# Cross attention in two layers on one core: four pairs of exponential tiles joined by the queue, chunk outputs copied by VectorE

## The chip, the cores and the metric

One core of a Trainium2 chip runs one program. The metric is device time in microseconds, measured on the chip. Three runs of the kernel before took 2210.05 us at the median (2208.82 to 2220.13). A trace belongs to one further execution, the profiled one.

## What is computed

The reference takes `x` of 2 x 1024 x 512 and a context of 2 x 2048 x 256, both f32, and applies four blocks, each with a residual:

```
x = x + _L0_xattn_ref(_layernorm(x, axis=-1), ctx_512, ...)
x = x + _L0_ffn_ref(_layernorm(x, axis=-1), ...)
x = x + _L1_xattn_ref(_layernorm(x, axis=-1), ctx_512, ctx_512, ...)
x = x + _L1_ffn_ref(_layernorm(x, axis=-1), ...)
```

The first block has 16 heads of 32 channels, and adds causal self attention over 1024 tokens to cross attention over 2048 context positions, each with its own softmax, before one output projection. The second is one expert of a feed-forward layer (GELU, 2048 wide) times a router probability. The third is cross attention with 16 heads over the same 2048 positions. The fourth is an int8-quantised product. The change lies in the attention of the first and the third block:

```
att = jnp.einsum('bhqd,bhkd->bhqk', q, k) * scale
y = jnp.einsum('bhqk,bhkd->bhqd', jax.nn.softmax(att, axis=-1), v)
```

## The kernel before, in words

Both attentions are made by one function, `attention` (L802), run as stage `att0` (first layer, cross and self) and stage `att1` (second layer, cross alone). Its unit of work is one group of four heads of one batch: 8 cross units in each stage, and in `att0` a causal unit after each cross unit. A unit has two chunks of 512 queries. A chunk of a cross unit has 16 steps, one for each tile of 128 keys, numbered m = 0 to 15 in this text; causal chunks have 4 and 8 steps. So `att1` is 16 chunks of 16 steps, and `att0` has 16 cross chunks and 16 causal ones.

One step makes one exponential tile: 128 keys x 4 heads x 512 queries in f32, 1 MB. The engines share it so:

- TensorE (L977 to L1059) makes the scores in PSUM, `sc`, in two parts of two heads each (`scores`, L979, the matmuls at L995), two and a half steps ahead of the rest; there is room for three parts. Then it multiplies the finished exponentials with the values into `po` (`values`, L1003, L1013), summed over the chunk's steps. `po` is a single PSUM bank, so the first values matmuls of a chunk wait for `o_copied`: the chunk before must have been copied out (L1010). TensorE also sums over keys for the denominators, with a matrix of ones into `pden`: once per chunk from the accumulated tile `acc` (`denominators`, L1027, L1036), in two halves of 256 queries at steps 6 and 8 of the next chunk, where that next chunk is a cross one; and for tiles whose adder is "pe", straight from the exponential tile (`sum_of_tile`, L1017, L1024), in two halves two steps apart.
- ScalarE (L1061) makes the exponentials, two instructions a step (L1081). After step 1 of the next chunk it copies the finished chunk's `po` to SBUF, `o` (`copy_output`, L1063, L1067).
- VectorE (L1101) adds the other exponential tiles into `acc` (`add`, L1103, L1124), two instructions a tile. Between these it turns the denominators over and inverts them (L1131, L1135, L1140), multiplies the output (`finish`, L1148) and splits the result into a high and a low f16 part (L1168, L1175).
- The queue of GpSimd (L1087) joins pairs of tiles: an accumulating DMA adds the first tile of a pair ("moved") onto the second ("late") in SBUF (L1093), as soon as TensorE has used the second. VectorE adds the second tile seven steps later (PAIR_LATER), for both. Between joins GpSimd splits pieces of later weights, for a few of the chunks.
- SyncE loads keys, queries and values of the unit after next, two steps after a unit ends in `att1`, and stores results.

Which adder a tile has is decided at L817 to L823 by the pairs that `attention` is called with and by PE_SUMS (L39). Chunks that another chunk of a cross unit follows ("ahead", L818), 23 in all (8 in `att0`, 15 in `att1`), have the pairs (2, 3), (7, 8), (12, 13), and tile 11 goes to TensorE. Tile 0 is taken along by the addition of tile 1. This leaves VectorE tiles 1, 4, 5, 6, 9, 10, 14, 15 and the second tiles 3, 8, 13: 11 tiles. The last cross chunks of each unit of `att0` and the last of `att1` have two pairs and two tiles for TensorE (PE_SUMS_LAST).

The order on each engine is the program's. `schedule` (L896) puts the finishing steps of a chunk behind steps of the next one by the LAG tables (L46, L47): where the next chunk is a cross one, the turning of the denominators comes after step 9, the inversion after 10, the spreading after 11, the multiplication after 12, the splits after 14 and 15. VectorE's loop (L1179) at step i adds tile i if it is VectorE's, then the second tile that falls due, then does what `schedule` has for i:

```
for i in range(S):
    if steps[i][5] == "dve":
        add(i)
    if i in late_at:
        add(late_at[i])
    at(i)
rest()
```

Exponential tiles live in a ring of five buffers (depth), pairs in buffers of their own, one for each pair of a chunk (L867, L886); ScalarE waits for whoever frees the buffer (L1073 to L1079).

Of the kernel before, what the change touches and what calls it, by code (L numbers as in the profile page):

```python
# [35 lines left out]
BOUND_MAX = 40.0  # L36
EPS = 1e-5
INT8_MAX, ROUND = 127.0, 1.5 * 2.0 ** 23
PE_SUMS, PE_SUMS_LAST = (11,), (10, 13)  # L39
PAIR_LATER = 7  # L40
HALVES = [slice(0, CH // 2), slice(CH // 2, CH)]
HALF_LATER = 2
PE_SUMS_CAUSAL = (3,)
# [758 lines left out]
def attention(nc, name, const, scr, units, loaded, slots, depth, pairs, pairs_last, spare=(), product=None, io=None, opening=None):  # L802
# [5 lines left out]
    with Stage(nc, name) as s:  # L808
        segments = list(dict.fromkeys(seg for seg, _ in units))
        uses = [[x for x, _ in units[:w]].count(seg) for w, (seg, _) in enumerate(units)]  # L810
        chunks, steps, ends = [], [], []
        for w, (seg, _) in enumerate(units):
            for qc in range(QC):
                kts = range(4 * qc + 4) if seg.causal else range(seg.kt)
                for m, kt in enumerate(kts):
                    cut = max(0, kt - 4 * qc) * P if seg.causal else 0
                    masked = seg.causal and kt >= 4 * qc  # L817
                    ahead = qc + 1 < QC or w + 1 < len(units) and not units[w + 1][0].causal  # L818
                    joined = () if seg.causal else pairs if ahead else pairs_last
                    direct_sums = PE_SUMS_CAUSAL if seg.causal else PE_SUMS if ahead else PE_SUMS_LAST  # L820
                    adder = "pe" if m in direct_sums and len(kts) > 4 and cut == 0 else "dve"
                    adder = "moved" if m in [a for a, _ in joined] else "late" if m in [b for _, b in joined] else adder
                    adder = adder if m else "none"  # L823
                    steps.append((w, len(chunks), kt, cut, masked, adder, m == 0, m == len(kts) - 1))
                chunks.append((w, qc, len(steps) - len(kts), len(steps)))
            ends.append(len(steps))
# [9 lines left out]
        stores = lambda w: sum(seg.final for seg, _ in units[:w + 1])  # L836
        direct = lambda c: [t for t in range(chunks[c][2], chunks[c][3]) if steps[t][5] == "pe"]
        halved = lambda c: c + 1 < NC and not unit(c + 1).causal
        sums_at = {}
        for t in range(S):  # L840
            if steps[t][5] == "pe":
# [6 lines left out]
        for t in range(S + PAIR_LATER):  # L848
            if t < S and steps[t][5] == "dve":
                turn[t] = len(turn) + 1  # L850
            if t in late_at:
                turn[late_at[t]] = len(turn) + 1
        slot, before, holder, in_ring, pair_of, pair_use, pair_uses = [], [], {}, 0, {}, {}, [0] * len(pairs)
        for t in range(S):
            if steps[t][5] == "moved":
                pair_of[t] = pair_of[t + 1] = sum(pair_uses) % len(pairs)
                pair_uses[pair_of[t]] += 1
                pair_use[t] = pair_use[t + 1] = pair_uses[pair_of[t]]
            if steps[t][5] in ("moved", "late"):
                k = depth + 2 * pair_of[t] + (steps[t][5] == "late")  # L860
            else:
                k, in_ring = in_ring % depth, in_ring + 1
            slot.append(k)
            before.append(holder.get(k))
            holder[k] = t

        own = depth + 2 * len(pairs) - len(spare)  # L867
        pt = s.sb("pt", [P, own, HPG, CH], F32)
        acc = s.sb("acc", [P, 2, HPG, CH], F32)
        o = s.sb("o", [P, 2, CH], F32)  # L870
# [12 lines left out]
        o_copied, den_done, den_read, inv_done, rcp_done, fin_done = s.sems("o_copied den_done den_read inv_done rcp_done fin_done")  # L883
        y_full, yh_done, y_done = s.sems("y_full yh_done y_done")
        stored = [s.sem(f"stored{k}") for k in range(slots // QC)]
        paired = [s.sem(f"paired{k}") for k in range(len(pairs))]  # L886

        def exps(i):

# [34 lines left out]
        with nc.Block() as block:  # L924
# [136 lines left out]
            @block.scalar  # L1061
            def _(act):
                def copy_output(c):  # L1063
                    act.wait_ge(pv_done, chunks[c][3])
                    if c >= 2:
                        act.wait_ge(fin_done, c - 1)
                    act.activation(o[:, c % 2, :], po[:], ACT.Copy).then_inc(o_copied, 1)  # L1067
# [34 lines left out]
            def _(dve):  # L1102
                def add(i):  # L1103
# [15 lines left out]
                    for pair in range(2):  # L1119
# [3 lines left out]
                            dve.wait_ge(add_done, 2 * (turn[i] - 2) + pair + 1)  # L1123
                        dve.tensor_tensor(a[:, heads, cut:CH], other[:, heads, cut:CH], p[:, heads, cut:CH], ALU.add).then_inc(add_done, 1)  # L1124

                def turn_denominators(c):

                    dve.wait_ge(den_done, c + 1)
                    if c:
                        dve.wait_ge(fin_done, c)  # L1130
                    dve.transpose(den[:], pden[:]).then_inc(den_read, 1)  # L1131
# [38 lines left out]
                def low_part(c):  # L1170
                    if not unit(c).final:
# [2 lines left out]
                    dve.wait_ge(yh_done, k + 1)  # L1174
                    dve.tensor_tensor(yl[:, k % slots, :], t_out[:, k % slots, :], yh[:, k % slots, :], ALU.subtract).then_inc(y_done, 1)  # L1175

                at, rest = schedule([(turn_denominators, lag(*LAG_TURNED)), (invert, lag(*LAG_INVERTED)), (spread, lag(*LAG_SPREAD)),
                                     (finish, lag(*LAG_SCALED)), (whole, lag(*LAG_WHOLE)), (high_part, lag(*LAG_HIGH)), (low_part, lag(*LAG_LOW))])
                for i in range(S):  # L1179
                    if steps[i][5] == "dve":  # L1180
# [966 lines left out]
def two_layers(nc: bass.Bass, io, out: bass.AP):  # L2147
# [12 lines left out]
    with Stage(nc, "const") as s:  # L2160
# [29 lines left out]
        with Stage(nc, "keys0") as s:  # L2190
# [6 lines left out]
            project_tokens(nc, io, scr, const, segments, first_units)  # L2197
            exact_shifts(nc, "exa0", const, scr, T, own, True, 0, [first_units[1]])
            exact_shifts(nc, "exa1", const, scr, TC, ctx0, False, 1, [first_units[0]])
            attention(nc, "att0", const, scr, [(seg, n) for k, n in enumerate(order) for seg in (segments[k % 2], segments[2])], [segments[0], segments[2]], 2, 5, ((2, 3), (7, 8), (12, 13)), ((2, 3), (6, 7)),  # L2200
                      io=io, opening=Opening(s, memory))
        clear_semaphores(nc)
        with Stage(nc, "keys1") as s:
# [4 lines left out]
            exact_shifts(nc, "exa2", const, scr, TC, ctx1, False, 2, [(segments[0], 0)])  # L2208
            product.place(segments[0])
            attention(nc, "att1", const, scr, [(segments[(b * HG + g) % 2], g * B + b) for b in range(B) for g in range(HG)], [segments[0]], 2, 5,  # L2210
                      ((2, 3), (7, 8), (12, 13)), ((2, 3), (6, 7)), (), product, io)
            quantised_product(nc, io, scr, const, product, out)


# [21 lines left out]
```

## Time and profile before

| | |
|---|---|
| median of 3 runs | 2210.05 us (2208.82 to 2220.13) |
| the profiled execution | 2208.39 us, its span 2206.7 us |
| TensorE matmuls busy | 2042.9 us, 93% |
| VectorE busy | 1561.4 us, 71% |
| ScalarE busy | 1395.4 us, 63% |
| GpSimd busy | 359.7 us, 16% |
| mean granted TensorE clock | 0.974 |

The span runs from the first to the last instruction; busy times are unions of the engine's instructions. Stage `att0` runs from about 434 to 1120 us, `att1` from about 1604 to 2100 us; between them lies the feed-forward layer, and behind them the quantised product. Busy instructions of one engine overlap a little at their ends, so a sequence's length is best read from the starts.

### The profile page before, as it was taken

Reading aid. Unit: us, or ns where it says so; the run is one execution under the profiler, and the core shown is the slowest. Engines: PE = TensorE matmul, PEld = TensorE weight load, DVE = VectorE, ACT = ScalarE, POOL = GpSimd, SP = SyncE. Lnnn points to the kernel's source line nnn. Section 1 sums busy time; section 2 is a strip of 40 time slices with the busy share of each in tenths; the row PEclk is TensorE's granted clock in tenths of the full one; section 3 lists DMA queues with packets and bytes.
Section 4 is the critical chain, followed back from the end, with each engine's and each line's share of the span. In section 5 each row is a group of like instructions: output and inputs, shape, how many; then the busy total and the mean of one; then the engine's idle time right before and its main releaser. Section 6 shows DMA issues by size and latency. Waiting matters only on the chain. (4 is left out here: it accounts for less than half of the span.)

```text
span 2206.7 us, 49715 instructions
## 1 busy us (share of the span) xinstructions
PE 2042.9 (93%) x21372; PEld 858.4 (39%) x21372; DVE 1561.4 (71%) x1901; ACT 1395.4 (63%) x1660; POOL 359.7 (16%) x354
## 2 busy tenths in 40 slices
PE   6997899799999999999969999999799999999986
PEld 2443344334434434434334444444333333333332
DVE  4555654288988988989966343432369999999967
ACT  3222322299999898998834222222199999999925
POOL 2323222100000000000303020201012330000004
PEclk9999899899999999999979999999899999999988
DMA  4655536463575666657434101030177777778631
GB/s 158 202 194 191 168 116 174 131 130 86 123 159 126 131 145 133 138 128 186 97 92 139 56 21 58 20 82 20 39 160 176 170 169 167 162 163 175 147 124 76
DMA packets 170841, 283.02 MB, mean 128 GB/s; under 512 B 19113, under 2 KB 121969, under 8 KB 158450
## 3 DMA queue, kind: packets, MB, share of 16 engines
q1 hardware_dynamic: 158082, 188.50, 30.1%
q0 software_dynamic: 12528, 91.23, 20.6%
q8 instruction: 171, 2.80, 0.5%
q14 instruction: 60, 0.49, 0.1%
HBM read 116.89 MB, written 71.50 MB: 85 GB/s over the span
## 5 line engine op out<-in xcount | busy, mean ns | idle before, releaser
L1081 ACT ACTIVATE att_pt<-att_sc 128x1024 f32<-128x1024 f32 (+1 forms) x1216 | 1093.7, 1061 | 39.3 <-PE att_sc L999 14.8
L1124 DVE TENSOR_TENSOR att_acc<-att_acc,att_pt 128x1024 f32<-128x1024 f32 (+2 forms) x752 | 840.3, 1176 | 91.5 <-ACT att_pt L1081 81.5
L995 PE MATMUL att_sc<-const_shared_q,const_shared_k 97*32 97x512 f16 x4096 | 284.2, 385 | 23.6 <-PEq L388 17.4
L995 PE MATMUL att_sc<-keys_ctx_q,keys_ctx_k 97*32 97x512 f16 x4096 | 281.2, 380 | 7.3 <-ACT att_pt L1081 7.0
L1013 PE MATMUL att_po<-att_pt,keys_ctx_v 128*32 128x512 f32 x2048 | 265.5, 595 | 0.0
L1013 PE MATMUL att_po<-att_pt,const_shared_v 128*32 128x512 f32 x2048 | 264.8, 593 | 0.0
L1093 POOL DMA_DIRECT2D att_pt<-att_pt x87 | 76.2, 876 | 1024.8 <-PE att_po L1013 1024.8
L995 PEld LDWEIGHTS att_sc<-const_shared_q,const_shared_k 97*32 97x32 f16 x4096 | 97.9, 96 | 263.8 <-issue 134.0
L995 PEld LDWEIGHTS att_sc<-keys_ctx_q,keys_ctx_k 97*32 97x32 f16 x4096 | 98.5, 96 | 244.6 <-issue 120.4
L1124 DVE TENSOR_TENSOR att_acc<-att_pt 128x1024 f32<-128x1024 f32 (+1 forms) x96 | 108.7, 1174 | 27.5 <-ACT att_pt L1081 24.8
L1665 DVE TENSOR_TENSOR ffn_htl<-ffn_h,ffn_hth 128x512 f16<-128x512 f32 x64 | 47.6, 748 | 97.2 <-POOL ffn_hth L1594 97.2
L1513 ACT ACTIVATE ffn_h<-ffn_main,ffn_b 128x512 f32<-128x512 f32 x64 | 44.0, 687 | 92.5 <-PE ffn_main L164 84.4
L995 PE MATMUL att_sc<-keys_own_q,keys_own_k 97*32 97x512 f16 (+3 forms) x1536 | 98.4, 327 | 3.0 <-issue 2.8
L162 PE MATMUL ffn_main<-ffn_w2h,ffn_hth 128*128 128x512 f16 x256 | 97.8, 382 | 2.8 <-DVE ffn_htl L1665 2.0
L163 PE MATMUL ffn_main<-ffn_xtl,ffn_w1h 128*128 128x512 f16 x256 | 98.0, 383 | 0.0
L162 PE MATMUL ffn_main<-ffn_xth,ffn_w1h 128*128 128x512 f16 x256 | 98.0, 383 | 0.0
L164 PE MATMUL ffn_main<-ffn_xth,ffn_w1l 128*128 128x512 f16 x256 | 97.8, 382 | 0.0
L163 PE MATMUL ffn_main<-ffn_w2l,ffn_hth 128*128 128x512 f16 x256 | 97.8, 382 | 0.0
L164 PE MATMUL ffn_main<-ffn_w2h,ffn_htl 128*128 128x512 f16 x256 | 97.6, 381 | 0.0
L1670 DVE SCALAR_TENSOR_TENSOR ffn_tmp<-ffn_main,ffn_b 128x512 f32<-128x512 f32 x16 | 11.1, 692 | 122.3 <-PE ffn_main L164 122.3
L1594 POOL CAST ffn_hth<-ffn_h 128x512 f16<-128x512 f32 x64 | 47.6, 747 | 287.6 <-ACT ffn_h L1513 287.2
L332 POOL TENSOR_TENSOR ctx_sq<-ctx_kh 128x512 bf16<-128x512 f16 x64 | 65.5, 1039 | 135.8 <-ACT ctx_kh L321 135.8
(260 smaller groups left out, 2901.5 us busy)
## 6 DMA issues: line engine op xcount, KB each, us to landing
att_pt<-att_pt POOLq DMA_DIRECT2D x87, 1024.0 KB, 8.4
VC<-ctx_v SPq DMA_DIRECT2D x16, 1024.0 KB, 4.2
KH<-ctx_kh SPq DMA_DIRECT2D x16, 512.0 KB, 3.0
KL<-ctx_kl SPq DMA_DIRECT2D x16, 512.0 KB, 4.0
const_shared_v<-VC SPq DMA_DIRECT2D x8, 1024.0 KB, 8.0
keys_ctx_v<-VC SPq DMA_DIRECT2D x8, 1024.0 KB, 8.6
const_shared_k<-KH SPq DMA_DIRECT2D x16, 384.0 KB, 10.5
keys_ctx_k<-KH SPq DMA_DIRECT2D x16, 384.0 KB, 9.2
```

What stands on the lines that cost most here:

```text
L162: pe.matmul(out, lh(k), rh(k), start=k == 0, stop=False)
L163: pe.matmul(out, lh(k), rl(k), start=False, stop=False)
L164: mm = pe.matmul(out, ll(k), rh(k), start=False, stop=k == n - 1)
L332: pool.tensor_tensor(sq[:, z, j, :], kh[:, z, j, :], kh[:, z, j, :], ALU.mult).then_inc(sq_done, 1)
L995: mm = pe.matmul(sc[keys, 2 * (u % SLOTS) + h, cut:CH], seg.k[0:SK, kt // TT, head, kt % TT * P + band * D:kt % TT * P + (band + 1) * D], ...
L1013: mm = pe.matmul(po[part, cut:CH], seg.v[:, kt, part], exps(i)[:, h, cut:CH], start=first, stop=last, skip_group_check=True)
L1081: act.activation(exps(i)[:, 2 * pair:2 * pair + 2, cut:CH], sc[:, 2 * (u % SLOTS):2 * (u % SLOTS) + 2, cut:CH], ACT.Exp, scale=EXP_SCALE). ...
L1093: pool.dma_start(out=exps(t), in_=exps(t - 1), accum_op=ALU.add).then_inc(paired[pair_of[t]], 16)
L1124: dve.tensor_tensor(a[:, heads, cut:CH], other[:, heads, cut:CH], p[:, heads, cut:CH], ALU.add).then_inc(add_done, 1)
L1513: act.activation(h32[:, j % 2, :], bank, ACT.Gelu, bias=b1[:, j:j + 1], scale=1.0 / WS).then_inc(free["f"], 1)
L1594: pool.tensor_copy(ht[0][:, j, :], h32[:, j % 2, :]).then_inc(hh_done, 1)
L1665: dve.tensor_tensor(ht[1][:, j, :], h32[:, j % 2, :], ht[0][:, j, :], ALU.subtract).then_inc(hl_done, 1)
```

## The change

- PE_SUMS goes: in the 23 chunks that a cross chunk follows, TensorE sums no tile alone.
- These chunks have four pairs, (2, 3), (5, 6), (8, 9) and (12, 13). VectorE keeps 1, 4, 7, 10, 11, 14, 15 and the second tiles 3, 6, 9, 13: again 11 tiles.
- The pair buffers stay three (PAIR_BUFFERS) and go round over the four pairs.
- In the same 23 chunks (`by_vector`) the output is copied by VectorE, in a function `copy_output` of its own, scheduled with lag 0: at step 0 of the next chunk, behind the additions of that step. ScalarE's `copy_output` returns at once for them.

```
-PE_SUMS, PE_SUMS_LAST = (11,), (10, 13)
+PE_SUMS_LAST, PAIR_BUFFERS = (10, 13), 3
...
-                    direct_sums = PE_SUMS_CAUSAL if seg.causal else PE_SUMS if ahead else PE_SUMS_LAST
+                    direct_sums = PE_SUMS_CAUSAL if seg.causal else () if ahead else PE_SUMS_LAST
...
+        by_vector = lambda c: halved(c) and not unit(c).causal
...
-                pair_of[t] = pair_of[t + 1] = sum(pair_uses) % len(pairs)
+                pair_of[t] = pair_of[t + 1] = sum(pair_uses) % PAIR_BUFFERS
...
-        own = depth + 2 * len(pairs) - len(spare)
+        own = depth + 2 * PAIR_BUFFERS - len(spare)
...
                 def copy_output(c):
+                    if by_vector(c):
+                        return
                     act.wait_ge(pv_done, chunks[c][3])
...
+                def copy_output(c):
+                    if not by_vector(c):
+                        return
+                    dve.wait_ge(pv_done, chunks[c][3])
+                    if c >= 2:
+                        dve.wait_ge(fin_done, c - 1)
+                    dve.tensor_copy(o[:, c % 2, :], po[:]).then_inc(o_copied, 1)
+
...
-                at, rest = schedule([(turn_denominators, lag(*LAG_TURNED)), (invert, lag(*LAG_INVERTED)), (spread, lag(*LAG_SPREAD)),
+                at, rest = schedule([(copy_output, lag(0, 0, 0)), (turn_denominators, lag(*LAG_TURNED)), (invert, lag(*LAG_INVERTED)), (spread, lag(*LAG_SPREAD)),
...
-            attention(nc, "att0", const, scr, [(seg, n) for k, n in enumerate(order) for seg in (segments[k % 2], segments[2])], [segments[0], segments[2]], 2, 5, ((2, 3), (7, 8), (12, 13)), ((2, 3), (6, 7)),
+            attention(nc, "att0", const, scr, [(seg, n) for k, n in enumerate(order) for seg in (segments[k % 2], segments[2])], [segments[0], segments[2]], 2, 5, ((2, 3), (5, 6), (8, 9), (12, 13)), ((2, 3), (6, 7)),
...
-                      ((2, 3), (7, 8), (12, 13)), ((2, 3), (6, 7)), (), product, io)
+                      ((2, 3), (5, 6), (8, 9), (12, 13)), ((2, 3), (6, 7)), (), product, io)
```

Two places show how the instructions move. The first is VectorE in `att1`, from the turning of one chunk's denominators (STREAM_TRANSPOSE of `att1_pden`) to that of the next. Additions that start a chunk read two exponential tiles (`att1_acc<-att1_pt`), the others read `att1_acc`. Before:

```order
L1131 STREAM_TRANSPOSE att1_den<-att1_pden 128x512
L1124 TENSOR_TENSOR att1_acc<-att1_acc,att1_pt 128x1024 x4
L1135 RECIPROCAL att1_inv<-att1_den 128x16
L1140 STREAM_TRANSPOSE att1_den<-att1_inv 128x512
L1148 TENSOR_TENSOR att1_t_out<-att1_o,att1_den 128x512
L1124 TENSOR_TENSOR att1_acc<-att1_acc,att1_pt 128x1024 x2
L1168 CAST att1_yh<-att1_t_out 128x512
L1124 TENSOR_TENSOR att1_acc<-att1_acc,att1_pt 128x1024 x4
L1175 TENSOR_TENSOR att1_yl<-att1_t_out,att1_yh 128x512
L1124 TENSOR_TENSOR att1_acc<-att1_pt 128x1024 x2
L1124 TENSOR_TENSOR att1_acc<-att1_acc,att1_pt 128x1024 x10
```

And in the changed kernel, for the same stretch:

```order
L1142 STREAM_TRANSPOSE att1_den<-att1_pden 128x512
L1127 TENSOR_TENSOR att1_acc<-att1_acc,att1_pt 128x1024 x4
L1146 RECIPROCAL att1_inv<-att1_den 128x16
L1127 TENSOR_TENSOR att1_acc<-att1_acc,att1_pt 128x1024 x2
L1151 STREAM_TRANSPOSE att1_den<-att1_inv 128x512
L1159 TENSOR_TENSOR att1_t_out<-att1_o,att1_den 128x512
L1127 TENSOR_TENSOR att1_acc<-att1_acc,att1_pt 128x1024 x4
L1179 CAST att1_yh<-att1_t_out 128x512
L1127 TENSOR_TENSOR att1_acc<-att1_acc,att1_pt 128x1024 x2
L1186 TENSOR_TENSOR att1_yl<-att1_t_out,att1_yh 128x512
L1127 TENSOR_TENSOR att1_acc<-att1_acc,att1_pt 128x1024 x2
L1135 COPY att1_o<-att1_po 128x512
```

Behind the copy come two additions that start the next chunk and six others. Between the transposition and the chunk's end there were five tiles (ten additions) and are now seven; between the chunk's start and the transposition there were six and are now four; the copy is the last of the row.

The second place is ScalarE in `att0`, at the end of the first chunk of a cross unit. `att0_sc` holds the scores; the instruction of 128x2x384 belongs to the causal unit that follows. Before:

```order
L1067 ACTIVATE att0_o<-att0_po 128x512
L1081 ACTIVATE att0_pt<-att0_sc 128x1024 x32
L1067 ACTIVATE att0_o<-att0_po 128x512
L1081 ACTIVATE att0_pt<-att0_sc 128x1024 x30
L1081 ACTIVATE att0_pt<-att0_sc 128x2x384 x2
```

In the changed kernel:

```order
L1084 ACTIVATE att0_pt<-att0_sc 128x1024 x4
L1070 ACTIVATE att0_o<-att0_po 128x512
L1084 ACTIVATE att0_pt<-att0_sc 128x1024 x62
L1084 ACTIVATE att0_pt<-att0_sc 128x2x384 x2
L1070 ACTIVATE att0_o<-att0_po 128x512
```

The copy between the two cross chunks is gone from ScalarE, and 62 exponentials stand together; the copies of the chunks that a causal one follows stay where they were.

## Rows read from the trace of the kernel before

**Rows 1.** The page: busy times of the engines, and the costliest group of instructions.
```profile
PE 2042.9 (93%) x21372; PEld 858.4 (39%) x21372; DVE 1561.4 (71%) x1901; ACT 1395.4 (63%) x1660; POOL 359.7 (16%) x354
...
L1081 ACT ACTIVATE att_pt<-att_sc 128x1024 f32<-128x1024 f32 (+1 forms) x1216 | 1093.7, 1061 | 39.3 <-PE att_sc L999 14.8
```

**Rows 2.** Windows, one chunk of the second stage: stretch, length, busy times, clock, DMA.
```profile
1668.50:1699.00 30.50, 30.17 (x424) 10.96 (x420) 30.30 (x29) 30.19 (x34) 6.86 (x6) 1.00 0.94 206
```

**Rows 3.** Timeline of ScalarE, second stage: start, length, instruction, idle before.
```profile
1760.13 0.60 ACT L1067 ACTIVATE att_o<-att_po 128x512 f32<-128x512 f32 x1 [0.19 <-PE att_po L1013]
...
1760.63 16.60 ACT L1081 ACTIVATE att_pt<-att_sc 128x1024 f32<-128x1024 f32 x18
...
1790.60 0.60 ACT L1067 ACTIVATE att_o<-att_po 128x512 f32<-128x512 f32 x1 [0.19 <-PE att_po L1013]
```

**Rows 4.** Timeline of VectorE over the same chunk.
```profile
1766.55 11.44 DVE L1124 TENSOR_TENSOR att_acc<-att_acc,att_pt 128x1024 f32<-128x1024 f32 x10
1777.91 0.71 DVE L1131 STREAM_TRANSPOSE att_den<-att_pden 128x512 f32<-128x512 f32 x1
1778.54 6.05 DVE L1124 TENSOR_TENSOR att_acc<-att_acc,att_pt 128x1024 f32<-128x1024 f32 x4
...
1788.42 0.42 DVE L1168 CAST att_yh<-att_t_out 128x512 f16<-128x512 f32 x1
1788.76 4.62 DVE L1124 TENSOR_TENSOR att_acc<-att_acc,att_pt 128x1024 f32<-128x1024 f32 x4
...
1793.90 1.22 DVE L1124 TENSOR_TENSOR att_acc<-att_pt 128x1024 f32<-128x1024 f32 x1
```

**Rows 5.** Timeline of TensorE around the second half of the denominators.
```profile
1775.68 0.60 PE L995 MATMUL att_sc<-const_shared_q,const_shared_k 97*32 97x512 f16 x8
1776.11 0.60 PE L1036 MATMUL att_pden<-att_acc,const_ones 128*32 128x256 f32 x8
1776.54 1.03 PE L1013 MATMUL att_po<-att_pt,const_shared_v 128*32 128x512 f32 x8
1777.40 0.82 PE L995 MATMUL att_sc<-const_shared_q,const_shared_k 97*32 97x512 f16 x12
```

**Rows 6.** DMA issues of 1768.10, alone, and of 1798.56, among loads: KB, us to landing.
```profile
att_pt<-att_pt POOLq DMA_DIRECT2D x1, 1024.0 KB, 7.0
...
att_pt<-att_pt POOLq DMA_DIRECT2D x1, 1024.0 KB, 13.4
```

**Rows 7.** DMA queues in 1799.5 to 1804.4, then in 1791.0 to 1851.8.
```profile
q1 hardware_dynamic: 673, 1.17, 81.9%
q0 software_dynamic: 9, 0.07, 7.2%
...
q0 software_dynamic: 861, 6.27, 50.7%
q1 hardware_dynamic: 3578, 3.94, 25.7%
```

**Rows 8.** Timeline of GpSimd: the issue of a join in the chunk of rows 3.
```profile
1768.10 0.86 POOL L1093 DMA_DIRECT2D att_pt<-att_pt  x1 [10.28 <-PE att_po L1013]
```

**Rows 9.** Waits of ScalarE in 455 to 1100: total us, times, longest.
```profile
ACT att_pt L1081 <- PE att_sc L999: 13.3, 22, 1.1
...
ACT att_pt L1081 <- PE att_po L1013: 10.1, 15, 0.9
```

**Rows 10.** Timeline of TensorE: first instructions after two stops.
```profile
1075.98 1.08 PE L1036 MATMUL att_pden<-att_acc,const_ones 128*32 128x256 f32 x8 [2.75 <-DVE att_acc L1124]
...
1574.61 1.76 PE L1395 MATMUL ffn_side<-const_ident,ffn_xn 128*128 128x128 f32 x7 [5.43 <-DVE ffn_xn L196]
```

**Rows 11.** Windows behind these stops; the clock is the last figure but two.
```profile
1076.00:1079.20 3.20, 3.20 (x24) 1.09 (x28) 3.20 (x3) 0.00 (x0) 0.00 (x0) 0.52 0.02 5
...
1574.00:1584.30 10.30, 7.67 (x25) 4.31 (x26) 3.33 (x6) 2.39 (x4) 0.00 (x0) 0.50 0.00 0
```

More of the change, by code:

```diff
@@ L852, in attention @@
                 turn[late_at[t]] = len(turn) + 1
-        slot, before, holder, in_ring, pair_of, pair_use, pair_uses = [], [], {}, 0, {}, {}, [0] * len(pairs)
+        slot, before, holder, in_ring, pair_of, pair_use, pair_uses = [], [], {}, 0, {}, {}, [0] * PAIR_BUFFERS
         for t in range(S):
             if steps[t][5] == "moved":
-                pair_of[t] = pair_of[t + 1] = sum(pair_uses) % len(pairs)
+                pair_of[t] = pair_of[t + 1] = sum(pair_uses) % PAIR_BUFFERS
                 pair_uses[pair_of[t]] += 1
@@ L885, in attention @@
         stored = [s.sem(f"stored{k}") for k in range(slots // QC)]
-        paired = [s.sem(f"paired{k}") for k in range(len(pairs))]
+        paired = [s.sem(f"paired{k}") for k in range(PAIR_BUFFERS)]
         def exps(i):
```

## The prediction, made before the changed kernel ran

> **What bounds the kernel now.** I read the page's busy line first, then the two attention stages by windows, then one chunk of the second stage engine by engine. The busy line [rows 1] has TensorE at 93% of a 2206.7 us span, and that invites one to count TensorE's work. A window as long as one chunk [rows 2] says otherwise: of 30.5 us, TensorE, ScalarE and VectorE are each busy for 30.2 to 30.3. So the question is not which engine is relieved, but which of the three is waited for at each chunk's end. ScalarE's timeline [rows 3] gives the period: its copies of the output stand at 1760.13 and 1790.60, 30.47 us apart. It pauses 0.19 us for TensorE before each copy, the copy takes 0.60, and 18 exponentials in 16.60 us give (16.60 - 1.06) / 17 = 0.91 us each (one lasts 1.06 [rows 1]), so 32 take 29.1. The rest is the copy and short stops where TensorE inserted a half sum. VectorE [rows 4] runs well behind ScalarE: at 1790.60 it is still in its last four additions (two tiles, to 1793.4), and only at 1793.90 does it start on tile 1 of the next chunk, whose exponentials ScalarE ended before 1790.60. Today nobody waits for that lag, since ScalarE copies the output.
>
> **The change, part by part.** 23 chunks change: 8 in the first stage, 15 in the second.
>
> *TensorE* loses two blocks of sums per chunk, 0.43 us each (eight matmuls of this form at 1776.11 are followed 0.43 later by the values' [rows 5]): 23 x 0.86 = 20 us of work. *ScalarE* loses 23 copies of 0.60, 14 us. What these are worth depends on who is late next.
>
> *VectorE* keeps 11 tiles of additions per chunk (8 direct and 3 joined before, 7 and 4 now) and gets the copy. No row shows it copying this PSUM tile to f32. Nearest above is its transposition of a PSUM tile of the same size, 0.63 us to the next start [rows 4]; nearest below its cast from SBUF, 0.34. I take 0.63, by the same source; the ends move the total by under 7 us. In sum VectorE has 22 x 1.135 (ten in 11.44, the last reaching 0.09 over the next start [rows 4]) = 25.0 us, 3.2 us of small operations (below) and the copy, 28.8 us: less than a 29.1 us chunk. The average fits.
>
> The order does not. VectorE obeys its program order, and the copy stands behind tiles 10, 3, 11, 6, 14, 15 and 9. Start from the point that ties it: its transposition L1131 needs TensorE's second half of the denominators, done at 1776.71 [rows 5]. In the new order only tiles 1, 4, 13 and 7 lie before it (9.1 us in some 15), so VectorE is free and waits there: start 1776.8. Today it is 15.99 us from that transposition to the next chunk's tile 1 (1777.91 to 1793.90 [rows 4]), with five tiles and all the small operations; 6.05 - 4.62 = 1.43 of it is waiting, since one group of four additions took so much more than the other. That leaves 14.56: five tiles x 2.27 and 3.2 of small work. The new order has the same small work and two tiles more: 14.56 + 2 x 2.27 = 19.1 us. The copy would start at 1795.9 and end at 1796.5, where ScalarE's ends at 1791.2 now: **5.3 us late.** Behind it TensorE stands: its values matmuls of the next chunk wait for o_copied, po has one buffer, and the later scores are queued behind them in order. ScalarE lives on the scores already made, about three exponentials, then stops.
>
> The period, from copy end to copy end: today 1760.73 to 1776.11 is 15.4 us to the denominators' second half. With three exponentials already ahead, the one that waits for the first new scores starts about 0.86 + 0.43 + 0.3 = 1.6 us after the copy, where today it starts at 1760.63 + 3 x 0.91 = 2.6 after it, so 1.0 us is won: 14.4. Then 0.6 for the matmuls and 0.1 to VectorE, 19.1, and the copy 0.6: **34.8 us against 30.47, +4.3.** The savings on TensorE and ScalarE are inside this figure: both become idle time. The first stage mixes these chunks with causal ones, but its changed chunk has the same VectorE order, and ScalarE's longest waits there are for TensorE [rows 9], none for VectorE, so nothing there takes the delay back. 23 x 4.3 = **99 us.**
>
> *Queue and DMA.* 23 more joins. POOL is busy 16% [rows 1], and its 0.86 us issues [rows 8] cost nothing there; were POOL busy with a split piece when a join falls due, tile 6 would come later by what is left of the piece, which I leave to the range. A join alone lands 7.0 us after its issue; one issued among a unit's operand loads lands after 13.4 [rows 6]. Tile 3's is issued at 1768.10 [rows 8] and would be wanted at 1776.8 + 0.63 + 2.27 = 1779.7, 11.6 later. In the six chunks of the second stage with loads it is 13.4 - 11.6 = 1.8 us late, and the chain to the copy moves with it: 6 x 1.8 = **11 us.** In the first stage it is 8 x 1.8 = 14 us at most, left to the range. Capacity: per unit the joins take 50.7% and the loads 25.7% of 60.8 us [rows 7]; with eight joins instead of six that is 41 + 15.6 = 57 us, under the 69.6 of two slow chunks.
> During the loads the queue of SP fills the engines and the join of 1798.56 moves hardly at all for 5 us (7.2% against 81.9% [rows 7]). The Trainium skill ("DMA: Bandwidth & Descriptors", section on queues, rings and completion order) says that each engine takes turns between its queues, packet by packet. By that a join would take twice its own 5.1 us, so land after 12.1, and the 11 us above would be 3. The row decides.
>
> *The clock.* TensorE would stand about 5 us at each of the 23 copies. Today its longest stop inside a stage, 2.75 us at 1075.98, is followed by 3.2 us at 0.52 of the full clock, the level of 1.2 GHz; after a stop of 5.43 us it is 10.3 us at 0.50; in the chunks themselves it is 1.00 [rows 2, 10, 11]. TensorE needs 0.86 + 0.86 = 1.72 us of each 1.82 us step [rows 5], so at half clock ScalarE waits for it. Cost per stop: 3.2 x 0.48 = 1.5 us by the first row, 5.2 by the second, none if the clock holds. I take 1.5, because that row is from an attention stage, dense with matmuls on both sides, as here: 23 x 1.5 = **35 us.**
>
> Sum: 99 + 11 + 35 = 145 us. The profiled execution took 2208.39 (span 2206.7), which gives **2353 us**; the median of the runs is 2210.05, 1.7 above it, which changes nothing here.
>
> **The rivals.** *VectorE keeps up (faster).* If it were at the copy by about 1791, ScalarE alone would set the chunk at 29.1 us: 23 x 1.3 = 31 us gained, about 2178. For it: the sum of 28.8. Against it: the addition to 1793.4 [rows 4], seven tiles in the last six steps, and the transposition's own wait. It decides the sign at a copy ending about 1 us later than today; I find 5.3. Chance 0.08.
> *The chain as above, but the clock holds*: 2208 + 110 = 2318. For it: the trace has few stops to judge by, and only one inside an attention stage. Against: that one, of 2.75 us, lowered it [rows 10, 11]. 0.20.
> *The clock stays down 10 us each time*: 23 x 5.2 = 120 in place of 35, 2438. 0.09.
> *Savings and lateness cancel*, or the order does not come out as read: no change, 0.05; but the built order shows the copy behind tile 9.
> My own case has 0.58.
>
> **How the numbers follow.** The likeliest gives 2353. Down to 2298 the range takes in the holding clock with a short copy (2318 - 7) and joins that land in time (11 less); up to 2410 it takes in twice the clock's loss (+35), first-stage joins (14) and POOL's pieces; outside lie the fast case, no change, and most of the third rival. About 0.5% is what a measurement of this kernel can tell from no change. Faster 0.08, same 0.05, slower 0.87.
>
> **What would show it.** Right: 23 COPY rows on VectorE of about 0.63; TensorE's values matmuls (L1014) waiting for that copy 23 times, about 5 us each, as the stages' longest waits; copies 36 us apart; the transposition waiting for the denominators; the clock row dropping to 1.2 GHz behind each stop; ScalarE's share of both stages lower. Wrong: ScalarE busy as before with copies under 30 us apart (the fast rival), a granted clock of 1.00 throughout, or waits that end at a join instead of at VectorE.

## The result, and the profile after

The changed kernel takes **2381.39 us** at the median of four runs (2379.55 to 2391.61), the kernel before 2211.16 on the same chip (2208.82 to 2220.13): a ratio of 1.078, 95% interval 1.074 to 1.081, or 170 us slower. I had forecast 2353, 145 us more, with 2410 as the upper end.

The page of the changed kernel, busy times and three groups of instructions (busy us, mean ns | idle time before them, and what ended most of it):

```profile
PE 2084.2 (88%) x21004; PEld 893.6 (38%) x21004; DVE 1569.6 (66%) x1924; ACT 1387.9 (58%) x1637; POOL 354.0 (15%) x377
...
L1084 ACT ACTIVATE att_pt<-att_sc 128x1024 f32<-128x1024 f32 (+1 forms) x1216 | 1097.7, 1043 | 223.4 <-PE att_sc L996 155.2
...
L1014 PE MATMUL att_po<-att_pt,keys_ctx_v 128*32 128x512 f32 x2048 | 287.7, 634 | 58.9 <-DVE att_o L1135 58.9
...
L1014 PE MATMUL att_po<-att_pt,const_shared_v 128*32 128x512 f32 x2048 | 282.7, 623 | 46.5 <-DVE att_o L1135 46.5
```

Against [rows 1]: TensorE has 368 matmuls fewer and is busy 41 us longer, since some of the others ran at half clock; ScalarE lost 23 copies. Its exponentials last the same (1094 us then, 1098 now), but the idle time ahead of them went from 39.3 to 223.4 us. The 105 us that TensorE's values matmuls stand (58.9 and 46.5) are all for one line that was not there before. All instructions of that line, with who waited for it (us, times):

```profile
L1135 DVE COPY att_o<-att_po x23: 677/680/686, 470.7 to 2233.8; 128x512 f32<-128x512 f32 x23
...
  PE att_po L1014: 105.3, 23
```

The waits of the second stage (us in total, times, longest):

```profile
ACT att_pt L1084 <- PE att_sc L996: 85.7, 31, 5.2
...
PE att_po L1014 <- DVE att_o L1135: 63.6, 15, 4.5
DVE att_den L1142 <- PE att_pden L1037: 45.8, 14, 3.7
...
ACT att_pt L1084 <- DMA att_pt<-att_pt: 20.8, 7, 4.5
...
DVE att_acc L1127 <- DMA att_pt<-att_pt: 17.4, 9, 3.8
```

The first three of these lines are one circle, and a chunk without loads shows it. TensorE around the denominators' second half, and then around the copy (start, length, instruction, idle before):

```profile
1866.15 0.64 PE L1037 MATMUL att_pden<-att_acc,const_ones 128*32 128x256 f32 x8
...
1884.84 1.14 PE L996 MATMUL att_sc<-keys_ctx_q,keys_ctx_k 97*32 97x512 f16 x16
1890.45 1.93 PE L1014 MATMUL att_po<-att_pt,keys_ctx_v 128*32 128x512 f32 x8 [4.46 <-DVE att_o L1135]
```

VectorE, from the transposition of one chunk to the copy:

```profile
1870.73 0.72 DVE L1142 STREAM_TRANSPOSE att_den<-att_pden 128x512 f32<-128x512 f32 x1 [2.53 <-PE att_pden L1037]
1871.38 4.59 DVE L1127 TENSOR_TENSOR att_acc<-att_acc,att_pt 128x1024 f32<-128x1024 f32 x4
...
1879.60 4.62 DVE L1127 TENSOR_TENSOR att_acc<-att_acc,att_pt 128x1024 f32<-128x1024 f32 x4
...
1887.35 2.35 DVE L1127 TENSOR_TENSOR att_acc<-att_acc,att_pt 128x1024 f32<-128x1024 f32 x2
1889.62 0.68 DVE L1135 COPY att_o<-att_po 128x512 f32<-128x512 f32 x1
1890.22 2.35 DVE L1127 TENSOR_TENSOR att_acc<-att_pt 128x1024 f32<-128x1024 f32 x2
```

VectorE reaches the transposition early and waits 2.53 us for TensorE. From its start to the copy's start there is no stop, and it takes 18.89 us, where the order before took 15.99 to the end of its chunk, with 1.43 of waiting in it [rows 4]. TensorE stands meanwhile, its scores for later tiles queued behind the values that wait for the copy. ScalarE then has nothing to work on:

```profile
1876.05 12.02 ACT L1084 ACTIVATE att_pt<-att_sc 128x1024 f32<-128x1024 f32 x13 [1.18 <-DVE att_acc L1127]
1893.27 1.02 ACT L1084 ACTIVATE att_pt<-att_sc 128x1024 f32<-128x1024 f32 x1 [5.21 <-PE att_sc L996]
```

And the clock. Windows of the same kernel, just behind that copy, then the 4.8 us that follow (length; busy times of PE, PEld, DVE, ACT, POOL; granted clock, DMA share, GB/s):

```profile
1890.40:1895.20 4.80, 4.75 (x32) 1.67 (x36) 2.17 (x2) 1.93 (x2) 0.00 (x0) 0.50 0.01 3
1895.20:1900.00 4.80, 4.80 (x72) 2.12 (x68) 4.11 (x4) 3.97 (x6) 0.64 (x1) 1.00 0.67 155
```

TensorE does 32 matmuls in the first window and 72 in the second: after a stop of 4.46 us it runs at half clock, the level of 1.2 GHz, just while ScalarE is waiting for scores.

In the middle of the second stage the copies end 36.1 to 37.5 us apart in chunks without operand loads (36.3 from 1853.97 to 1890.30), and 38.4 to 41.4 in the six with them; they were 30.47 apart [rows 3]. Of the 170 us, about 60 are in the first stage, and the rest in the second.

### The profile page after: what moved, and what is told of

It is laid out like the page before. It is cut to its first block and busy times, and to the rows that moved or that the text cites. A ratio compares the mean times of both kernels' runs of the same rounds, so it can differ in the third digit from the quotient of the medians.

```text
span 2377.8 us, 49002 instructions
## 1 busy us (share of the span) xinstructions
PE 2084.2 (88%) x21004; PEld 893.6 (38%) x21004; DVE 1569.6 (66%) x1924; ACT 1387.9 (58%) x1637; POOL 354.0 (15%) x377
## 5 line engine op out<-in xcount | busy, mean ns | idle before, releaser
L1084 ACT ACTIVATE att_pt<-att_sc 128x1024 f32<-128x1024 f32 (+1 forms) x1216 | 1097.7, 1043 | 223.4 <-PE att_sc L996 155.2
L1014 PE MATMUL att_po<-att_pt,keys_ctx_v 128*32 128x512 f32 x2048 | 287.7, 634 | 58.9 <-DVE att_o L1135 58.9
L996 PE MATMUL att_sc<-const_shared_q,const_shared_k 97*32 97x512 f16 x4096 | 296.6, 397 | 36.9 <-ACT att_pt L1084 19.0
L1014 PE MATMUL att_po<-att_pt,const_shared_v 128*32 128x512 f32 x2048 | 282.7, 623 | 46.5 <-DVE att_o L1135 46.5
L996 PE MATMUL att_sc<-keys_ctx_q,keys_ctx_k 97*32 97x512 f16 x4096 | 293.9, 395 | 18.0 <-ACT att_pt L1084 17.6
L1096 POOL DMA_DIRECT2D att_pt<-att_pt x110 | 95.0, 864 | 1199.5 <-PE att_po L1014 1181.7
L996 PEld LDWEIGHTS att_sc<-const_shared_q,const_shared_k 97*32 97x32 f16 x4096 | 112.1, 99 | 284.2 <-issue 136.0
L996 PEld LDWEIGHTS att_sc<-keys_ctx_q,keys_ctx_k 97*32 97x32 f16 x4096 | 112.9, 99 | 266.3 <-issue 128.7
L1014 PEld LDWEIGHTS att_po<-att_pt,keys_ctx_v 128*32 128x32 f32 x2048 | 68.4, 115 | 113.0 <-issue 72.2
L1014 PEld LDWEIGHTS att_po<-att_pt,const_shared_v 128*32 128x32 f32 x2048 | 68.7, 114 | 98.5 <-issue 51.5
```

Source lines behind the costliest of these rows:

```text
L996: mm = pe.matmul(sc[keys, 2 * (u % SLOTS) + h, cut:CH], seg.k[0:SK, kt // TT, head, kt % TT * P + band * D:kt % TT * P + (band + 1) * D], ...
L1014: mm = pe.matmul(po[part, cut:CH], seg.v[:, kt, part], exps(i)[:, h, cut:CH], start=first, stop=last, skip_group_check=True)
L1084: act.activation(exps(i)[:, 2 * pair:2 * pair + 2, cut:CH], sc[:, 2 * (u % SLOTS):2 * (u % SLOTS) + 2, cut:CH], ACT.Exp, scale=EXP_SCALE). ...
L1096: pool.dma_start(out=exps(t), in_=exps(t - 1), accum_op=ALU.add).then_inc(paired[pair_of[t]], 16)
```

## The experiments

Nine kernels ran. Each ratio is to runs of the kernel before on the same chip: median 2213.07 for pairs_only, copy_only, no_lone_sum and copy_before_late, 2210.47 for clock_kept and no_reloads, 2208.43 for the other three. Where two kernels that ran on different chips are compared below, their difference carries up to 3 us of that.

### One part at a time

**pairs_only**: the new pairs and no lone sum, but the copy left to ScalarE.

```
-        by_vector = lambda c: halved(c) and not unit(c).causal
+        by_vector = lambda c: False
```

> The changed kernel with the copy of every chunk left on ScalarE; the four pairs and the missing lone sums stay. Theory (the late copy behind VectorE's seven tiles makes the loss): TensorE's stops at the copies go, the clock stays at 1.00 and the time falls back to within 10 to 35 us of the kernel before, 2221 to 2246, the rest being tile 13's buffer, which waits for the addition of tile 3, and joins late among loads. Rival (the fourth join and its traffic make the loss): the time stays above 2330.

2250.81 us (2247.52 to 2253.91), ratio 1.017 (1.015 to 1.020): 38 us slower, 5 beyond my upper end, so the pairs cost more than I gave them. I had also expected the clock to stay at 1.00; it falls for 3.4 us in each of five loaded chunks of the second stage. ScalarE around one of its copies:

```profile
1872.26 9.27 ACT L1084 ACTIVATE att_pt<-att_sc 128x1024 f32<-128x1024 f32 x10 [1.19 <-DVE att_acc L1127]
1881.31 0.71 ACT L1070 ACTIVATE att_o<-att_po 128x512 f32<-128x512 f32 x1
1881.80 18.58 ACT L1084 ACTIVATE att_pt<-att_sc 128x1024 f32<-128x1024 f32 x20
1903.75 1.94 ACT L1084 ACTIVATE att_pt<-att_sc 128x1024 f32<-128x1024 f32 x2 [3.37 <-DMA att_pt<-att_pt]
```

Four pairs go round in three buffers, so tiles 12 and 13 take over the buffers of tiles 2 and 3. Tile 13 waits for VectorE's addition of 3, 1.2 us in each of eight chunks of the second stage, and makes them 31.1 us long; and tile 12 waits for the join of 2 onto 3 where loads slow that down, 3.4 us here, 18.4 in six chunks. I had not followed that second wait: my working looked only at who adds tile 3. A buffer more, which would part the two, was not tried.

**copy_only**: the copy on VectorE, with the pairs and the lone tile of before.

```
-                    direct_sums = PE_SUMS_CAUSAL if seg.causal else () if ahead else PE_SUMS_LAST
+                    direct_sums = PE_SUMS_CAUSAL if seg.causal else (11,) if ahead else PE_SUMS_LAST
...
-                      ((2, 3), (5, 6), (8, 9), (12, 13)), ((2, 3), (6, 7)), (), product, io)
+                      ((2, 3), (7, 8), (12, 13)), ((2, 3), (6, 7)), (), product, io)
```

(The first stage likewise.)

> The kernel before with the copy of the 23 chunks moved to VectorE, pairs and lone sums as before. The chain from the denominators to the copy then holds five tiles, 14.6 us instead of 19.1, so my sum for the period is 14.4 + 0.7 + 14.6 + 0.6 = 30.3 us, what it is today. Theory: an unloaded chunk keeps 30 to 31 us, chunks with loads lose some 2 to 4, in all 2220 to 2245. Rival (a copy on VectorE behind the additions costs 4 to 5 us whatever the pairs are): 23 x 4.5 and the clock, above 2310.

2267.05 us (2261.70 to 2274.26), ratio 1.025 (1.022 to 1.028): 54 us slower, and my expectation missed. Its second-stage chunks take 32.1 to 36.9 us, where I had worked out about 30.5; only one is that short. VectorE to the end of a loaded chunk, and the copy that ends the next one; then a window behind the first of these copies:

```profile
1848.30 2.36 DVE L1127 TENSOR_TENSOR att_acc<-att_acc,att_pt 128x1024 f32<-128x1024 f32 x2 [1.82 <-DMA att_pt<-att_pt]
...
1858.85 2.36 DVE L1127 TENSOR_TENSOR att_acc<-att_acc,att_pt 128x1024 f32<-128x1024 f32 x2 [1.63 <-DMA att_pt<-att_pt]
1861.13 0.68 DVE L1186 TENSOR_TENSOR att_yl<-att_t_out,att_yh 128x512 f16<-128x512 f32 x1
1861.73 0.68 DVE L1135 COPY att_o<-att_po 128x512 f32<-128x512 f32 x1
...
1894.73 0.68 DVE L1135 COPY att_o<-att_po 128x512 f32<-128x512 f32 x1
```

```profile
1862.60:1867.70 5.10, 5.10 (x35) 1.69 (x39) 2.42 (x3) 1.94 (x2) 0.00 (x0) 0.50 0.38 119
```

A join that lands late moves the copy directly: TensorE waits for it 10 times in this stage, 36.6 us in all. The rest is the clock. Behind the stop at this copy TensorE runs 5.2 us at half clock, and the next chunk, which has no loads, takes 33.0 us, which is 30.4 plus half of those 5.2. The same subtraction leaves 30.4 in the three unloaded chunks after it too, and 31.7 in the three before it. So the period that I had worked out was right for chunks without loads and at full clock. Twelve of the 23 copies have such a stretch behind them, 48 us in all; if each costs half its length, that is 24 of the 54 us, an estimate. Before the change the same late joins cost ScalarE nothing, as VectorE's lag had no follower.

**no_lone_sum**: the kernel before, tile 11 added by VectorE too (12 tiles for it).

```
-PE_SUMS, PE_SUMS_LAST = (11,), (10, 13)
+PE_SUMS, PE_SUMS_LAST = (), (10, 13)
```

> The kernel before with PE_SUMS empty: tile 11 of the 23 chunks is added by VectorE, three pairs, copy on ScalarE. Theory: TensorE's 20 us of sums were nearly hidden; VectorE gets 2.3 us more a chunk, 27.6 + 2.3 = 30.6 us of work, about the period: between 2 us faster and 10 slower, 2209 to 2221. Rival (TensorE bounds the stages): up to 20 us faster, 2191.

2213.95 us over ten runs (2209.03 to 2221.24), ratio 1.001 (1.000 to 1.003): no difference in sum, but not because the sums cost nothing. Seven chunks of the second stage take 30.2 us here, where they took 30.47, and seven of the first 29.8 to 29.9, where they took 30.4 to 30.5. Four others of the second stage take 31.6 to 31.7, since VectorE with a tile more comes late to the accumulated tile, and ScalarE then waits for TensorE. The waits of the second stage:

```profile
PE att_pden L1036 <- DVE att_acc L1124: 9.1, 14, 1.7
...
ACT att_pt L1081 <- PE att_sc L995: 6.8, 6, 1.5
```

So some 6 of TensorE's 20 us (an estimate from these chunks) did show where VectorE kept up, in spite of my "nearly hidden", and the twelfth tile took them back. The run relieves one engine by loading another, and does not price the sums alone.

### Where the copy stands

**copy_before_late**: the changed kernel, the copy ahead of the additions of step 0, so six tiles after the transposition instead of seven.

```
+                copy_at, _ = schedule([(copy_output, lag(0, 0, 0))])
...
                 for i in range(S):
+                    copy_at(i)
```

(and taken out of the list of `at`).

> The changed kernel with VectorE's copy put ahead of the addition of the late tile 9 at step 0 of the next chunk: one tile, 2.27 us, less in the chain. Theory (the chain sets the period): stops at the copies shorter by 2.3 us, 4.5 to 2.2 us, and the period 34.0 in place of 36.3; 23 x 2.27 = 52 us less than the changed kernel, 2329, and as low as 2290 if the shorter stops leave the clock up. Rival (the wait is for something else, DMA or TensorE's values): no change, 2381.

2304.01 us (2302.01 to 2305.82), ratio 1.041 (1.039 to 1.043): 77 us less than the changed kernel. The stop is shorter by one tile, 2.27 us, as the row of TensorE behind the copy shows:

```profile
2161.71 1.93 PE L1014 MATMUL att_po<-att_pt,keys_ctx_v 128*32 128x512 f32 x8 [2.19 <-ACT att_pt L1084]
```

(The profile names ScalarE as the one that ended it: its last exponential and VectorE's copy ended within 0.03 us of each other here, at 2161.59 and 2161.56.) 23 x 2.27 is 52 us. The other 25 go with the granted clock, 0.959 over the span against 0.944: behind the copies TensorE is at half clock for 53 us in all, against 104 in the changed kernel, and half of the difference is 26, an estimate.

**copy_later**: the copy with lag 1, behind the addition of the next chunk's tile 1.

```
-                at, rest = schedule([(copy_output, lag(0, 0, 0)), (turn_denominators, lag(*LAG_TURNED)), (invert, lag(*LAG_INVERTED)), (spread, lag(*LAG_SPREAD)),
+                at, rest = schedule([(copy_output, lag(1, 1, 1)), (turn_denominators, lag(*LAG_TURNED)), (invert, lag(*LAG_INVERTED)), (spread, lag(*LAG_SPREAD)),
```

> The changed kernel with VectorE's copy one step later, behind the addition of tile 1: one tile, 2.27 us, more in the chain. Theory (the chain sets the period, tile by tile): TensorE's stops 6.7 us in place of 4.46, 23 x 2.27 = 52 us above the changed kernel, 2433, with the clock's loss unchanged or a little larger, up to 2450. Rival (the stop is bounded by something other than VectorE's order): under 2400.

2437.21 us (2430.60 to 2442.84), ratio 1.104 (1.101 to 1.106): 56 us more than the changed kernel. The stop again:

```profile
1922.49 1.08 PE L1014 MATMUL att_po<-att_pt,keys_ctx_v 128*32 128x512 f32 x4 [6.73 <-DVE att_o L1135]
```

2.19, 4.46 and 6.73: each tile that the copy stands behind is 2.27 us of stop, and nothing takes it back. The chunks say the same once half of the time at half clock is taken off them: unloaded ones are then 32.4, 34.6 and 36.9 us. The copy's place on VectorE sets the time.

### The clock and the loads

**clock_kept**: the changed kernel with 40 matmuls of sums whose result nobody reads (five blocks into `pden`) ahead of each of the 23 waits for the copy, so that TensorE works through the stop.

```
+                    if first and chunk and by_vector(chunk - 1):
+                        pe.wait_ge(den_read, chunk - 1)
+                        for _ in range(5):
+                            for h in range(HPG):
+                                pe.matmul(pden[h * D:(h + 1) * D, :], const["ones"][:, 0:D], exps(i)[:, h, :], start=True, stop=True, skip_group_check=True)
                     if first and chunk:
                         pe.wait_ge(o_copied, chunk)
```

> The changed kernel, but TensorE runs five blocks of sums of the current exponential tile into pden, 4.3 us of matmuls whose result nobody reads, before each of the 23 waits for the copy. Theory (half clock behind each stop costs time): stops fall to under 1 us, the granted clock stays 1.00 in the stages, the unloaded period is 34.8 instead of 36.3, and the time is 23 x 1.5 to 23 x 2.4, 35 to 55 us, under the changed kernel: 2326 to 2346. Rival (the slow clock is hidden in ScalarE's own waiting): 2381 as before, or more.

2336.30 us (2332.41 to 2344.66), ratio 1.058 (1.055 to 1.061): as expected, and 45 us under the changed kernel with 920 matmuls more. TensorE's timeline, then a window behind the copy:

```profile
1827.64 4.47 PE L1014 MATMUL att_pden<-att_pt,const_ones 128*32 128x512 f32 x40
1832.18 1.07 PE L1019 MATMUL att_po<-att_pt,const_shared_v 128*32 128x512 f32 x8
```

```profile
1832.00:1867.00 35.00, 34.10 (x448) 11.92 (x448) 29.71 (x31) 29.57 (x32) 8.37 (x9) 1.00 0.68 144
```

The clock stays at 1.00 for the whole chunk, and chunks without loads take 34.6 us in the middle of the second stage (one 35.3) instead of 36.1 to 37.5. It does not stay up everywhere: in four of the six loaded chunks of the second stage it falls once, for 3.4 or 6.8 us. The values still start just when the copy ends; what is gained comes behind it.

**no_reloads**: the changed kernel without the operand loads of all units but the first ones, so later units work on the first ones' operands and their results are not the reference's.

```
-                work += [(load_at(w), load, w) for w in range(len(units)) if uses[w]]
+                work += []
```

(with the waits for these loads set to the first).

> The changed kernel without the operand loads of all units but the first of each segment, so later units compute with the first units' keys, queries and values: that part of the computation is left out. Theory: the loaded chunks of the second stage (38.4 to 41.4 us) fall to the 36.3 of the others, 22 us in all, the first stage gives some 3: about 2356. Joins land after 7 to 9 us everywhere and no engine waits for a join. Rival (the excess of those chunks has another cause, the buffers that go round three for four pairs): they stay above 38 us and the time stays at 2381.

2363.48 us (2359.69 to 2366.32), ratio 1.070 (1.067 to 1.072): 18 us less, and 7 above the 2356 that I had expected. Every chunk in the middle of the second stage now takes 37.2 to 37.6 us, none 38 to 41, and from its second chunk on joins land after 7 to 9 us. But I had expected the 36.3 of the changed kernel's own undisturbed chunks. Windows around one stop (TensorE's values start at 1912.72, after 4.46 us):

```profile
1910.60:1914.00 3.40, 1.28 (x8) 0.43 (x12) 3.40 (x5) 0.00 (x0) 0.00 (x0) 0.67 0.48 159
1914.00:1917.50 3.50, 3.50 (x28) 1.25 (x24) 0.84 (x1) 1.95 (x2) 0.00 (x0) 0.50 0.00 0
1917.50:1920.00 2.50, 2.50 (x32) 0.99 (x28) 1.30 (x2) 1.14 (x3) 0.00 (x0) 0.78 0.00 0
```

Here the clock goes to half during the stop (0.67 over the first window) and stays there until about 1918.6, 5.9 us behind it, and 5.3 to 5.9 in every chunk of this stretch. In the changed kernel it stays there 4.8 us behind the stop at 1890.45 (above), and elsewhere 2.9 to 5.9. Two windows of the changed kernel behind stops, at the start of chunks without loads:

```profile
1779.20:1782.60 3.40, 3.40 (x28) 1.49 (x24) 1.86 (x2) 1.02 (x2) 0.00 (x0) 0.50 0.54 166
1930.40:1936.20 5.80, 5.80 (x40) 1.98 (x44) 3.10 (x3) 1.96 (x2) 0.00 (x0) 0.50 0.25 75
```

The first chunk takes 36.3 us, the second 37.5. Both are 34.6 plus half of the time at half clock, and so is every chunk without loads in the second stage of these two kernels but the last, within 0.1 us. Part of what the loads' absence gave went to the clock.

**clock_no_reloads**: both edits together (again with the first units' operands throughout).

> The changed kernel with both: the blocks of unread sums before each wait for the copy, and no operand loads of later units (that part of the computation is left out). What is left of the change is the order of VectorE alone. Theory: every chunk of the second stage has the 34.6 us that unloaded chunks have with the clock kept, and my sum 23 x 4.3 = 99 us is all that remains: 2300 to 2320. Rival (there is a further cost of the fourth join beside order, loads and clock): above 2325.

2305.44 us (2303.56 to 2310.83), ratio 1.044 (1.042 to 1.046): every second-stage chunk but the first and the last now takes 34.6 us. VectorE over one of them, in the lines of this kernel (L1147 is the transposition, L1140 the copy):

```profile
1919.00 0.68 DVE L1140 COPY att_o<-att_po 128x512 f32<-128x512 f32 x1
...
1934.70 0.72 DVE L1147 STREAM_TRANSPOSE att_den<-att_pden 128x512 f32<-128x512 f32 x1 [3.59 <-PE att_pden L1042]
...
1953.58 0.68 DVE L1140 COPY att_o<-att_po 128x512 f32<-128x512 f32 x1
```

What is left is 97 us. It is the order of VectorE, 23 x 4.11 = 95 by these chunks, and some 4 us in one chunk beside GpSimd's pieces (below), to within the spread of the runs. (The kernel before has a little of the loads' cost in it too: in six units of the first stage its copy of the causal unit's first chunk comes 6.8 to 8.1 us after the one ahead of it, where 6.7 is the time without loads: 5 us in all. Against a kernel before without loads, which was not run, the difference could be up to 102.)

**pairs_no_reloads**: pairs_only without the later operand loads.

> Four pairs, copies on ScalarE, no operand loads of later units (that part of the computation is left out). In the run with the loads, loaded chunks of the second stage took 32.7 to 34.4 us and the others 31.1, and ScalarE waited 3.4 us there for the join whose buffer tile 12 takes over. Theory (joins late among loads, with three buffers for four pairs): all chunks take 31.1, the six late ones give back 6 x 3 = 18 us: 2228 to 2238. Rival (the loaded chunks are long for another reason): 2250 as with the loads.

2226.42 us (2219.14 to 2228.16), ratio 1.006 (1.004 to 1.009), a little under my range. Its chunks take 31.1 us each. So of the pairs' 38 us, 18 are there without later loads (15 of them 23 x 0.66, the chunk of 31.13 against 30.47, with tile 13's wait for the addition of tile 3), and 20 come with the loads: joins that land late, and the clock that falls in five of those chunks.

## Why the prediction was right, and where its sizes were off

**The bound.** Three engines were full at once, and the question was who is late at the chunk's end: right. no_lone_sum shows it from one side (less work for TensorE and more for VectorE changed nothing in sum), the changed kernel from the other.

**VectorE's order, 99 us.** Measured 97 with clock and loads taken out, some 4 of it beside GpSimd's pieces. The steps of it: transposition to copy 19.1 us, measured 18.89; a copy of 0.63, measured 0.68 with 0.60 to the next start; a stop of about 5 us, measured 4.46 in the second stage and 5.06 in the first, where the multiplied output is also added to the self-attention's (L1166) in the same chain; a period of 34.8, measured 34.6 in clock_kept. The first rival, VectorE keeps up, rested on the sum of 28.8 us of work, and falls: the work fits in the average and not in the order. copy_later and copy_before_late move the time by the tile that they move.

**Loads, 11 us.** Right in kind, too small: 31 us with the clock held at the stops (clock_kept against clock_no_reloads), 18 with the clock falling. The term that was mis-sized is the 1.8 us for each of six chunks. In clock_kept the six loaded chunks of the second stage exceed 34.6 by 0.7, 1.8, 2.5, 4.2, 3.2 and 2.6: 15.0, or 2.5 each. (Up to 8.5 of that may be the clock's: it falls in four of these chunks, for 17 us together. No run parts the two.) The join does not always land after the 13.4 of the row I took. In the changed kernel's third loaded chunk, the stretch's rows (KB, us to landing) begin

```profile
att_pt<-att_pt POOLq DMA_DIRECT2D x1, 1024.0 KB, 14.1
const_shared_k<-KH SPq DMA_DIRECT2D x1, 384.0 KB, 14.2
```

and three joins in a row of each such chunk need 12.5 to 16.0 us; with four pairs they are issued 5.6 us apart, where two followed each other after 9.8 before. The second join had needed 13.3 or more in six chunks of the kernel before too; I had charged the first alone. What they hold up is also more than tile 3's addition: ScalarE in two loaded chunks of the changed kernel,

```profile
1913.55 1.94 ACT L1084 ACTIVATE att_pt<-att_sc 128x1024 f32<-128x1024 f32 x2 [3.52 <-DMA att_pt<-att_pt]
...
1992.49 1.94 ACT L1084 ACTIVATE att_pt<-att_sc 128x1024 f32<-128x1024 f32 x2 [4.51 <-DMA att_pt<-att_pt]
```

waits for the join whose buffer tile 12 takes over. Of the rest of the 31, about 12 lie in the first stage, within the 14 that I had left to the range.

By the rule of the Trainium skill ("DMA: Bandwidth & Descriptors", queues, rings and completion order) that an engine takes turns between its queues, packet by packet, the join would have landed after 12.1, by my estimate. The rows of before decided for 13.4, and the joins of the changed kernel needed up to 16.0: the trace does not agree with even turns here. My 12.1 also took equal packets, where by [rows 7] the join's are 7.3 KB on average and the loads' 1.1, so that even turns would favour the join. Why it got 7.2% beside 81.9% no run here shows.

**The clock, 35 us.** Right in kind: it fell behind 22 of the 23 stops. The size was 45 us (changed kernel against clock_kept) to 58 (no_reloads against clock_no_reloads), so 2.0 to 2.5 a stop against my 1.5. The way of pricing was right, half of the time at half clock; the time was not. The row I took it from has 3.2 us, and that is near for some stops only: with 3.4 us the chunk takes 36.3, 1.7 over 34.6, and with 5.9 it takes 37.5, and the stop costs 2.9. Behind the 23 stops of the changed kernel it is 104 us in all, 4.5 on average. The rival with a clock that holds would have been 2318, the one with 10 us at half clock 2438; the measured kernel lies between, nearest to my own case.

**The sum.** 97 for the order, 45 to 58 for the clock, 18 to 31 for loads; each of the two latter is smaller when the other is there, and together they are 76 us (2381.39 against 2305.44) where I had 46. With the 97 that makes 173. **GpSimd's pieces**, which I left to the range, are seen once, in the last cross unit of the first stage. VectorE's timeline there:

```profile
1106.11 3.56 DVE L1127 TENSOR_TENSOR att_acc<-att_acc,att_pt 128x1024 f32<-128x1024 f32 x2
...
1110.94 3.44 DVE L1127 TENSOR_TENSOR att_acc<-att_acc,att_pt 128x1024 f32<-128x1024 f32 x2
...
1115.33 3.31 DVE L1127 TENSOR_TENSOR att_acc<-att_acc,att_pt 128x1024 f32<-128x1024 f32 x2
...
1118.90 2.35 DVE L1127 TENSOR_TENSOR att_acc<-att_acc,att_pt 128x1024 f32<-128x1024 f32 x2
...
1124.04 0.68 DVE L1135 COPY att_o<-att_po 128x512 f32<-128x512 f32 x1
```

Two additions take 3.31 to 3.56 us instead of 2.35 while GpSimd splits weights, three times, and the stop at this copy is 8.81 us, 3.75 above the 5.06 of the others. That is about 4 us, once.

**What neither part alone shows.** The pairs cost 38 us and the copy 54, and both together 170: 78 us more than the two in sum. Most of it is in the order again. With loads and the clock's share set aside, a second-stage chunk takes 30.47 us before, 31.1 with the pairs alone, 30.4 with the copy alone (in five chunks of that kernel; three take 31.7), and 34.6 with both. With the old pairs five tiles stand between the transposition and the chunk's end, with the new ones seven; with the copy on ScalarE nobody minds. So the new pairs alone only lengthen a chain without a follower, and the copy alone gives a follower to a shorter chain.

## What to carry to other kernels

Before an operation moves to an engine with "room", write out what stands between the last point where that engine waits for another and the place of the operation, and who waits behind it. The average load says whether a move can fit, the chain says whether it does; an engine that lags harmlessly can become the bound once it has to release a single buffer, as here. Two changes that are each small can multiply when one lengthens the chain that the other makes critical. And where TensorE is made to stand, charge the slow clock behind each stop as well as the stop, here 2.0 to 2.5 us for 4.5, or half of the time that the engine then spent at half clock.

## What I had not expected of the hardware

- One and the same stop of TensorE, 4.46 us, is followed by 3.4 to 5.9 us at half clock in the changed kernel, and so by 1.7 to 2.9 us of loss. Stops of 2.19 us in copy_before_late brought the clock down in part of the chunks too.
- 40 matmuls per stop whose result nobody reads made the kernel 45 us faster, with nothing else changed.
- Three joins of 1 MB in a row, 5.6 us apart and beside operand loads, took up to 16.0 us each, against 7 to 9 without loads.
- Additions on VectorE took up to 1.5 times as long (3.56 against 2.35 for two) beside work of GpSimd.
